# Norm chains by tile pairs, with the second half's rest moved into the stages behind them

### What is the reference?

```python
x = x + _layernorm(_L0_attn_ref(_layernorm(x), ...))
x = x + _layernorm(_L0_ffn_ref(_layernorm(x), ...))
x = x + _layernorm(_L1_attn_ref(_layernorm(x), ...))
x = x + _layernorm(_L1_ffn_ref(_layernorm(x), ...))

def _layernorm(x, axis=-1, eps=1e-05):
    m = jnp.mean(x, axis=axis, keepdims=True)
    v = jnp.var(x, axis=axis, keepdims=True)
    return (x - m) / jnp.sqrt(v + eps)
```

### Which lines change?

A new stage `chain` stands in for `norms` at all four places between and behind the layers. DVE takes tiles as their pairs are ready, adds the epsilon and makes the negated mean times rstd; POOL has only the power. Of the second half, the sums of tiles 6 and 7, their statistics, the normal tiles, the transposes and the split run later: before FFN0 in its steps 0 to 4, before attention 1 behind the first two units of projections, before the router with only the transposes behind the first product of FFN1. At two places DVE's work goes there too (`rest_later`). The first halves' normal tiles, ACT's before, are DVE's. The fillers are fewer: 16 for 36, 24 for 46, 17 for 37.

```diff
+    class Rows:
...
+        def close(self, dve, hf):
+            ts = slice(4 * hf, 4 * hf + 4)
+            dve.wait_ge(Rows.own, Rows.own_count)
+            for t in range(4 * hf, 4 * hf + 4):
+                dve.bn_aggr(mv[:, t, :], stats[:, t, :]).then_inc(Rows.own, 1)
+                Rows.own_count += 1
+            dve.wait_ge(Rows.own, Rows.own_count)
+            dve.tensor_scalar(rstd[:, ts], mv[:, ts, 1], EPS, None, ALU.add).then_inc(Rows.eps, 1)
+        def power(self, pool, hf):
+            ts = slice(4 * hf, 4 * hf + 4)
+            pool.wait_ge(Rows.eps, self.base + hf + 1)
+            pool.tensor_tensor(rstd[:, ts], rstd[:, ts], mhalf[:, ts], ALU.pow).then_inc(Rows.pow, 1)
+        def wait(self, eng, hf):
+            eng.wait_ge(Rows.pow, self.base + hf + 1)
+    def chain(tag, work, src, ready, transposed=True, keep=None, banks=(0, 1, 2, 3), turn_later=False, rest_later=False):
+        post = Rows()
+        pre = Rows() if transposed else None
...
+        class Chain(Stage):
+            x, features, kept = s_new, turned, s_keep
+            def stat(dve, t):
+                dve.wait_ge(ready, t // 2 * 2 + 2)
+                post.stat(dve, t, src(t))
+            def mean(dve, hf):
+                ts = slice(4 * hf, 4 * hf + 4)
+                post.wait(dve, hf)
+                dve.scalar_tensor_tensor(nmean[:, ts], mv[:, ts, 0], -1.0, rstd[:, ts], ALU.mult, ALU.mult)\
+                    .then_inc(Rows.mean, 1)
+            def add(dve, t):
+                dve.wait_ge(s_scaled, y0 + t + 1)
+                dve.tensor_tensor(x_res[:, t, :], x_res[:, t, :], work[:, t, :], ALU.add).then_inc(s_new, 1)
+                if transposed:
+                    dve.wait_ge(s_new, t + 1)
+                    pre.stat(dve, t, x_res[:, t, :])
+            def normal(dve, hf):
+                pre.wait(dve, hf)
+                for t in range(4 * hf, 4 * hf + 4):
+                    dve.tensor_scalar(work[:, t, :], x_res[:, t, :], mv[:, t, 0:1], rstd[:, t:t + 1], ALU.subtract, ALU.mult)\
+                       .then_inc(s_normal, 1)
...
+            def rest_adds(dve):
+                Chain.add(dve, 6)
+                Chain.add(dve, 7)
+                pre.close(dve, 1)
+            def rest_normal(dve):
+                Chain.normal(dve, 1)
+            def rest_lo(dve):
+                Chain.lo(dve, 2)
+                Chain.lo(dve, 3)
+            def vector(dve):
+                for t in range(4):
+                    Chain.stat(dve, t)
+                post.close(dve, 0)
+                Chain.stat(dve, 4)
+                Chain.stat(dve, 5)
+                Chain.mean(dve, 0)
+                Chain.stat(dve, 6)
+                Chain.add(dve, 0)
+                Chain.add(dve, 1)
+                Chain.stat(dve, 7)
+                post.close(dve, 1)
+                Chain.add(dve, 2)
+                Chain.add(dve, 3)
+                if not transposed:
+                    Chain.mean(dve, 1)
+                    for t in range(4, NT):
+                        Chain.add(dve, t)
+                    return
+                pre.close(dve, 0)
+                Chain.mean(dve, 1)
+                Chain.normal(dve, 0)
+                Chain.add(dve, 4)
+                Chain.add(dve, 5)
+                Chain.lo(dve, 0)
+                Chain.lo(dve, 1)
+                if not rest_later:
+                    Chain.rest_adds(dve)
+                    Chain.rest_normal(dve)
+                    Chain.rest_lo(dve)
+            def gpsimd(pool):
+                for rows in (post, pre):
+                    if rows:
+                        for hf in range(2):
+                            rows.power(pool, hf)
+            def turn(pe, hf):
+                pe.wait_ge(s_normal, n0 + 4 * hf + 4)
+                for c in range(NC):
+                    for i in range(4):
+                        m = pe.transpose(PS[:, banks[2 * hf + c], P * i:P * i + P], work[:, 4 * hf + i, P * c:P * c + P], ident[:])
+                    m.then_inc(turned.t, 1)
+            def scaled_by(eng):
+                eng.wait_ge(s_scaled, y0 + NT)
+            def tensor(pe):
+                if transposed:
+                    Chain.turn(pe, 0)
+                    if not turn_later:
+                        Chain.turn(pe, 1)
...
+            def rest_hi(act):
+                for k in (2, 3):
+                    Chain.hi(act, k)
+            def rest_keep(act):
+                for k in (2, 3):
+                    Chain.keep_one(act, k)
+            def scalar(act):
+                for hf in range(2):
+                    act.wait_ge(Rows.mean, mean0 + hf + 1)
+                    for t in range(4 * hf, 4 * hf + 4):
+                        act.activation(work[:, t, :], src(t), ACT.Identity, bias=nmean[:, t:t + 1], scale=rstd[:, t:t + 1])\
+                           .then_inc(s_scaled, 1)
+                if not transposed:
+                    return
+                for k in range(2):
+                    Chain.hi(act, k)
+                if keep:
+                    for k in range(2):
+                        Chain.keep_one(act, k)
+                if not rest_later:
+                    Chain.rest_hi(act)
+                    if keep:
+                        Chain.rest_keep(act)
+        return Chain
...
     stages.append(att0)
     out0 = out_projection("out0", att0, lambda pe: pe.wait_ge(s_wlo, 4), bo_st)
     stages.append(out0)
-    stages.append(between(36, 0, lambda pe: None))
+    stages.append(between(16, 0, lambda pe: None))
     work0 = sb("work0", [P, NT, D], F32, 70 * K)
-    post0 = pre_f0 = norms("to_f0", work0, bank_tile, lambda dve, hf: dve.wait_ge(out0.ready, 4 * hf + 4), keep=res_t)
+    post0 = pre_f0 = chain("to_f0", work0, bank_tile, out0.ready, keep=res_t, banks=(0, 1, 5, 6), turn_later=True, rest_later=True)
     stages.append(post0)
 
 
...
                         pe.wait_ge(s_xl, 2 * (q - 1))
                 if k >= 4:
                     pe.wait_ge(s_g, k - 3)
-                else:
+                elif k < 2:
                     pe.wait_ge(pre_f0.kept, k + 1)
+                    pe.wait_ge(pre_f0.features.lo, pre_f0.features.base + k + 1)
                 h = slice(HALF * hf, HALF * hf + HALF)
                 product(pe, PS[:, k % 4, :], lambda c: w_up_hi[:, n, c, :], lambda c: w_up_lo[:, n, c, :],
                         lambda c: xhi[:, c, h], lambda c: xlo[:, c, h], NC).then_inc(s_up, 1)
...
                 pe.wait_ge(s_glo, k + 1)
                 if n == 0 and q:
                     pe.wait_ge(s_acc, 2 * q)
+                if k == 0:
+                    pe.wait_ge(pre_f0.kept, 4)
+                    pe.wait_ge(pre_f0.features.lo, pre_f0.features.base + 4)
                 for m in range(NC):
                     mm = product(pe, PS[:, 5 + m, :], lambda c: w_dn_hi[:, n, P * m:P * m + P],
                                  lambda c: w_dn_lo[:, n, P * m:P * m + P], lambda c: g_hi[:, k % 3, :],
...
                             spread(q, e)
                 if k < NK0:
                     up(k)
+                if k == 2:
+                    pre_f0.turn(pe, 1)
                 for q in range(NQ):
                     if k == gate_slot(q):
+                        if q == 0:
+                            pre_f0.scaled_by(pe)
                         gate(q)
                 if 1 <= k <= NK0:
                     inner(k - 1)
...
                         if q >= 2:
                             act.wait_ge(s_dn, N0 * (q - 1))
                         act.activation(wt0[:, q % 2, :], PS[0:96, 7, :], ACT.Copy).then_inc(s_gE, 1)
+                if k == 4:
+                    pre_f0.rest_keep(act)
                 if k == 2:
                     act.wait_ge(s_gs, 3)
                     act.activation(g_e[:], g_w[:], ACT.Exp).then_inc(s_gx, 4)
...
                         act.wait_ge(s_sg, k - 1)
                     act.activation(h_hi[:, k % 2, :], PS[:, k % 4, :], ACT.Identity, bias=b_up[:, k % N0:k % N0 + 1])\
                        .then_inc(s_hhi, 1)
+                if k == 3:
+                    pre_f0.rest_hi(act)
                 keep_spread(k, 0)
                 q = sum_slot(k - 1)
                 if q is not None and q < 2:
...
                     for part in range(2):
                         if k == gate_part_slot(q, part):
                             gate(q, part)
+                if k == 0:
+                    pre_f0.rest_adds(dve)
+                if k == 1:
+                    pre_f0.rest_normal(dve)
+                if k == 3:
+                    pre_f0.rest_lo(dve)
                 if k in A1_SLOTS:
                     attn1_hi(dve, A1_SLOTS.index(k))
 
...
     stages.append(Ffn0)
     back0 = tokens_again("f0", xc_t, lambda pe, hf: pe.wait_ge(s_acc, 2 * NQ))
     stages.append(back0)
-    stages.append(between(46, 0, lambda pe: pe.wait_ge(s_g, NK0)))
+    stages.append(between(24, 0, lambda pe: pe.wait_ge(s_g, NK0)))
```

(128 more changed lines are left out.)

### What did one profiled run look like?

The page is one execution under the profiler, slowest core; times in us unless marked ns, Lnnn a source line. Parts: engine busy times, 40 slices in busy tenths (PEclk is TensorE's granted clock), DMA queues, the critical chain, the costliest instruction groups (busy, mean ns, idle before and its releaser), DMA issues.

```text
span 918.7 us, 14116 instructions
## 1 busy us (share of the span) xinstructions
PE 853.9 (93%) x5196; PEld 558.0 (61%) x5196; DVE 585.5 (64%) x892; ACT 466.2 (51%) x905; POOL 358.4 (39%) x448
## 2 busy tenths in 40 slices
PE   7879999999879999998899999898999999999994
PEld 5623333333668677776644443377788888888883
DVE  5689999994376777765567777355644544544444
ACT  4137888888465646632046676744433333333423
POOL 3221114420115445334245455330336555655632
PEclk9859999999999999998869999997999999999998
DMA  8877720100002000000983000000111011010001
GB/s 242 173 195 141 124 62 9 63 1 3 1 1 95 1 1 0 1 1 21 266 138 96 25 1 3 1 2 0 70 70 37 33 69 69 1 69 1 0 1 46
DMA packets 22184, 49.02 MB, mean 53 GB/s; under 512 B 5252, under 2 KB 9540, under 8 KB 20836
## 3 DMA queue, kind: packets, MB, share of 16 engines
q0 software_dynamic: 11040, 31.27, 13.7%
q1 hardware_dynamic: 10932, 16.79, 6.9%
q10 hardware_dynamic: 144, 0.07, 0.0%
HBM read 36.58 MB, written 13.63 MB: 55 GB/s over the span
## 4 chain that ended last, share of the span: by engine, by line
PE 67%; DVE 15%; ACT 6%; issue 5%; DMA 4%; POOL 2%; SPq 1%; ACTq 0%; DVEq 0%; POOLq 0%
PE PS L555 37%; PE PS L849 10%; PE PS L831 9%; DVE mx L924 6%; PE PS L800 5%; ACT pt L890 3%; DVE stats L333 2%; DMA q_t<-scr_q 1%; DVE f_g L1341 1%; PE PS L805 1%; PE PS L819 1%; ACT g_hi L1249 1%; DMA wraw<-in_w_attn 1%; PE PS L812 1%; DVE x_res L389 1%
## 5 line engine op out<-in xcount | busy, mean ns | idle before, releaser
L924 DVE TENSOR_REDUCE mx<-PS 128x2 f32<-128x1024 f32 (+1 forms) x224 | 246.6, 1109 | 38.1 <-PE PS L800 17.3
L890 ACT ACTIVATE pt<-PS 128x512 f32<-128x512 f32 x448 | 222.9, 550 | 88.5 <-PE PS L831 88.5
L1836 DVE TENSOR_TENSOR m_glo<-m_g,m_ghi 128x512 fp32r<-128x512 f32 x64 | 82.6, 1290 | 127.6 <-ACT m_ghi L1816 127.6
L849 PE MATMUL PS<-pt,vaug 128*32 128x256 f32 (+1 forms) x1664 | 140.2, 387 | 1.9 <-ACT o_t L899 0.9
L1852 POOL TENSOR_TENSOR m_sw<-m_s,wb 128x512 f32<-128x512 f32 x64 | 82.7, 1292 | 138.2 <-ACT m_s L1682 112.3
L1682 ACT ACTIVATE m_s<-PS 128x512 f32<-128x512 f32 x64 | 38.3, 598 | 166.4 <-PE PS L555 166.4
L831 PE MATMUL PS<-q_t,k_t 64*128 64x512 f32 x448 | 108.8, 481 | 7.7 <-ACT pt L890 6.2
L800 PE MATMUL PS<-k_t,q_t 64*128 64x512 f32 (+1 forms) x448 | 97.5, 432 | 9.1 <-DVE mx L924 7.1
L831 PEld LDWEIGHTS PS<-q_t,k_t 64*128 64x128 f32 x448 | 43.1, 187 | 102.0 <-ACT pt L890 83.9
L555 PE MATMUL PS<-xhi,w_hi 128*128 128x512 f32 x256 | 100.9, 394 | 0.0
L555 PE MATMUL PS<-xhi,w_lo 128*128 128x512 f32 x256 | 100.6, 393 | 0.0
(11 more groups left out here) (241 smaller groups left out, 1476.1 us busy)
## 6 DMA issues: line engine op xcount, KB each, us to landing
stage<-in_w_f POOLq DMA_DIRECT2D x7, 1536.0 KB, 7.1
k_t<-scr_k POOLq DMA_DIRECT2D x6, 512.0 KB, 6.8
stage<-in_w_f POOLq DMA_DIRECT2D x6, 512.0 KB, 3.8
k_t<-scr_k POOLq DMA_DIRECT2D x8, 256.0 KB, 4.3
scr_k<-parts SPq DMA_DIRECT2D x8, 256.0 KB, 3.8
q_t<-scr_q POOLq DMA_DIRECT2D x8, 256.0 KB, 7.7
q_t<-scr_q POOLq DMA_DIRECT2D x4, 512.0 KB, 6.2
q_t<-scr_q POOLq DMA_DIRECT2D x2, 1024.0 KB, 11.7
```

Source lines behind the costliest of these rows:

```text
L849: m = pe.matmul(PS[32 * j:32 * j + 32, 7, lo - 256 * half:256], vaug[:, kt, w:w + 32], pt[:, s % 4, par, lo:hi], start=kt == 0, stop=s + 1 ...
L890: act.activation(pt[:, s % 4, par, q0:HALF], PS[:, 4 + (2 * s + par) % 3, q0:HALF], ACT.Exp, scale=0.25).then_inc(s_e, 1)
L924: dve.tensor_reduce(mx[:, u % 4, qt:qt + 5:4, kh], PS[:, 2 * (n % 2):2 * (n % 2) + 2, 0:w], AX.X, ALU.max).then_inc(s_max, 1)
L1836: dve.tensor_tensor(m_glo[:, k % 3, :], m_g[:, k % 2, :], m_ghi[:, k % 3, :].bitcast(F32), ALU.subtract)\
```

### How long did it take before?

| what | value |
|---|---|
| time, median of 3 runs (lowest, highest) | 919.8 us (919.61, 925.29) |
| profiled execution, its time / its span | 920.87 / 918.7 us |
| PE busy | 853.9 us, 93% |
| DVE busy | 585.5 us, 64% |
| ACT busy | 466.2 us, 51% |
| POOL busy | 358.4 us, 39% |
| granted PE clock, 249 to 262 us (norms before FFN0) | 1.00 |
| granted PE clock, 402 to 421 us (norms before attention 1) | 0.88 |
| granted PE clock, 421 to 434 us (its projections) | 0.91 |
| granted PE clock, 610 to 626 us (norms before the router) | 0.96 |
| granted PE clock, 626 to 633 us (router) | 0.50 |

### What happened to the run time?

Change in run time: +1.1%.

The changed kernel takes 931.4 us (median of 4 runs, 929.61 to 933.86) against 920.0 us: 1.0112 times the time before, with a 95% interval of 1.0068 to 1.0157. It is slower by about 11 us. The profiled execution is the longest of the four, with a span of 932.1 us against 918.7 us.

The account below looks back on a forecast made before the run. It took one chain through DVE, GpSimd and ScalarE as the bound where the change acts, not PE or transfers. Gains of 1, 2.5, 1.5 us and nothing sum to 5 us: 914.8 us, 8 times in 10 between 908 and 921.

Parts of the forecast that it names:

- First products 3 to 4 us earlier at each place: Before FFN0, the second attention and the router: shorter GpSimd work and a later second half bring first products 3 to 4 us forward.
- FFN0's first steps take the same DVE work back and PE stops at the second half's transposes: 1 us stays: FFN0's start: returned DVE work and a PE stop use up most of the lead, leaving 1 us gained.
- The projections hide the rest: 2.5 us stays: Before the second attention: 12.5 us of products on PE can cover the second half's later work, leaving 2.5 us gained.
- The router: 1.5 us stays: Before the router: it needs both halves, one product passes ahead, its 6.97 us may shorten on warmer PE; 1.5 us gained.
- The other side, fewer fillers and a cold PE, 924.5 us: Projections and router: cold PE makes their 12.5 and 6.97 us grow by half, losing 9.7 us; no chance of its own.
- The last norm: nothing: The norm at the end: it has no second stage, so no gain was expected.

Follow-up runs that it names:

- the run with both edits: The changed kernel with the old numbers of fillers (36, 46, 37) and DVE's rest ahead of FFN0's own steps; 925.0 us, 1.0059 times the kernel before.

### Why was the prediction wrong?

The prediction was 914.8 us, 908 to 921, from 5 us gained; measured were 11 us lost. The main cause is FFN0's start, which was to gain 1 us and loses 4.1: its stretch went from 38.93 to 43.04 us, and the kernel before with the change at this place alone is 1.0047 times as long (1.0027 to 1.0067). Two costs share it. PE idles for 4.07 us behind the fewer fillers, and its granted clock falls to 0.50 for the transposes and the first product; and PE stands for 3.27 us in step 2 until DVE has the second half's normal tiles.

Counted from the first filler, the first product came 1.4 us earlier than before (at 11.3 us, 12.7 before), step 1's product 0.1 us later (16.0, 15.9), the product that now stands behind the second half's transposes 3.3 us later (23.75, 20.45), and the end of the stretch 4.1 us later. So the half clock took back the lead, 1.5 us, the stop put 3.2 us on top, and the rest came behind it.

The runs bear the stop out better than the clock. With the old fillers, and the stop left, the stretch was 42.88 us. With the old fillers and DVE's rest ahead of FFN0's own steps, which ends the stop, three executions took 38.49, 40.07 and 41.66 us, the longer two with the clock at about half for some microseconds. With DVE's rest early and the few fillers the one execution read took 42.84 us, at half clock for 13 us. How much of the 4.1 us each cost has on its own stays open.

- **First products 3 to 4 us earlier at each place.** Too much. They came about 3 us earlier before attention 1 (14.8 us behind the statistics against 17.7 in PE's timeline, 18.0 in the chain), 2.1 us at the router's place (20.0 us behind the output projection's transposes, where the router's first matmul stood at 22.1) and 1.4 us before FFN0. At FFN0 half clock explains at most 0.9 us of what is missing (the transposes took 1.98 us and not 1.06). The rest was never there: before the change the first product came 3.1 us behind the first half's transposes, with both halves in it; with one half alone and at full clock, as the old fillers gave it, 2.8 us. The second half's normal tiles (1.38 us) had run beside the first half's transposes and split, so to take them off the path gained 0.2 us.

- **"FFN0's first steps take the same DVE work back and PE stops at the second half's transposes: 1 us stays."** This is the step that failed. Both events were foreseen, but priced together at 2 to 3 us of a lead of 3 to 4; the lead was 1.4 us and the stop alone took 3.2. The work that DVE takes back does not fill a gap: tiles 6 and 7 with their statistics, 2.2 us long (268.62 to 270.81 us), stand between the gate's first part and the next step's `h_lo`, the normal tiles (1.38 us) behind the gate's second part, and DVE works through from 266.58 us without a pause. PE's next products stand in its queue behind those transposes. The gate's weights reach their transposes 28.0 us behind the first filler instead of 25.1, and ACT's two late copies into `res_t`, 1.20 us together, then stand ahead of the silu that PE waits for (1.12 us).

- **The projections hide the rest: 2.5 us stays.** Wrong, with a small size. The stretch is 1.56 us longer in the profile and 1.54 us with the change at this place alone, whose total does not differ measurably from before (1.0012, 0.9989 to 1.0035); unchanged, the place took 47.69 to 48.50 us in four executions. The lead goes into the second half's transposes, which now stand between products (0.8 us), a wait of 1.15 us before the first unit of the second half, and the clock at the stage's end: from 446.8 to 456.5 us PE ran at 0.50, through the last products and the 15 fillers ahead of the attention (6.42 us instead of 5.29), where before it stood near half for 4 us (0.57 from 443.2 to 447.2 us).

- **The router: 1.5 us stays.** Wrong: 2.5 us are lost. What was hoped for did happen: the router's matmuls ran warm, 1.85 and 2.03 us instead of 6.97. But the last 16 of them start 28.0 us behind the output projection's transposes (642.80 - 614.80) where all 32 started at 22.1 us (626.08 - 604.01), so the weights' transposes came no earlier (37.1 us against 37.0). With one product already spent, only one is left to cover the 17 small steps on the weights, 16 of them DVE's; PE idles for 2.67 us, and the transposes and the broadcast behind it run at 0.50 (1.91 us and 7.62 us), where before the broadcast ran at 1.00. The old fillers alone did not mend it (45.85 us against 46.44); the old norms and order at this place did (43.05 us).

- **The other side, fewer fillers and a cold PE, 924.5 us.** The way was seen, and part of the loss came by it, but for less than the 9.7 us it was priced at and mostly elsewhere. In the kernel before, the fewer fillers alone cost 0.36% (1.0018 to 1.0053; 925.1 us against 920.4 by the medians). Of that the profile shows 0.8 us at the norms and projections and a gain of 1.5 us at the router, where it was priced, 0.9 us at FFN0's start, and 3.1 us in the second attention, which was not thought of.

- **The last norm: nothing.** Right: the last stretch, with the last norm in it, differs by 0.11 us.

With the change left in only at FFN0's start, there with the old fillers and DVE's rest ahead of the steps, and at the last norm, the kernel took 918.3 us, 0.9982 times before (0.9953 to 1.0012): what was lost is regained, and a gain is too small to measure.

What stays open is the second attention. It took 154.9 us before and 157.5 us after with the same program, by a longer time at a clock of 0.50. The instructions just ahead of it do not settle it: with the new chain and the old fillers there it took 154.42 us in one execution and 157.43 in another, and with the old norms and the old fillers 154.9 to 157.5. But in all four executions with the fewer fillers ahead of the projections it took 157.5 us or more, so they may bring it about; no run changes these fillers alone. The three single places add up to 0.9% of the 1.1%; the intervals are too wide to say what the rest is.

### What carries over to other kernels?

Before work is moved off a chain into the next stage, list what that engine does there and which in-order queue waits behind it: pieces of 2.2 and 1.4 us on DVE became a stop of 3.3 us on PE. Before work is taken off a path, check that it lies on it alone: the second half's work had run beside the first half's, and 0.2 us came of it before FFN0. Cutting filler matmuls is a change of its own, to be timed by itself: here it cost 0.36% in the kernel before, most of it in the profile not where the fillers stood but in an attention behind them. When two costs run side by side, undoing one can show almost nothing (0.16 us at FFN0's start here, as the clock fell behind the stop instead), so the other has to be undone too before either is called harmless.

### What did the runs show of the hardware?

The granted clock fell to 0.50 after a single idle stretch of PE of about 4 us, and the same eight transposes took 1.98 us and not 1.06. The Trainium skill says under "TensorE: Matmul & The Clock Gate", Part 1: "the default state is throttled, and activity releases the throttle." The rows of FFN0's start agree: 0.98 over the idle window, 0.50 behind it, 1.00 again at 266.4 us.

Not expected was that the clock can stay low although PE is shown busy. Two windows of the second attention in the changed kernel:

```profile
470.00:480.00 10.00, 9.69 (x48) 4.31 (x48) 6.75 (x10) 3.54 (x11) 5.81 (x14) 0.50 0.49 98
480.00:490.00 10.00, 10.00 (x60) 4.22 (x56) 4.34 (x6) 3.45 (x9) 2.44 (x6) 0.50 1.43 218
```

PE is busy for 19.69 of 20 us, and the clock is 0.50. By the sentence quoted, activity should have released it; in these rows it did not, and the measurement decides. Before the change the clock in this attention was 0.50 as well, from its first few microseconds on, but it was back at 1.00 about 25 us behind the first scores; here it took about 34.

Nor was it expected that one program takes two times, the longer with a lower clock. The kernel that keeps only FFN0's and the last place of the change had eight runs of 917.4 to 919.1 us, all at a mean granted clock of 0.962, and two of 926.7 and 927.3 us at 0.952 and 0.948. The trace of the first of these two shows part of the difference at FFN0's start: its instructions there are those of the run with old fillers and DVE's rest ahead of FFN0's own steps (38.49 us), and it took 41.66 us.

```profile
249.98:291.64 41.66, 37.12 (x165) 30.20 (x163) 29.33 (x81) 24.28 (x43) 9.53 (x10) 0.92 0.07 24
...
262.00:266.00 4.00, 4.00 (x19) 3.77 (x18) 2.60 (x10) 0.69 (x1) 1.08 (x2) 0.52 0.02 6
```

The clock was 0.52 in these 4 us, over the end of the first product and the gate's small matmuls, with PE busy throughout; in the run with both edits it was 1.00 in the same window. In both, PE had idled for 1.81 us just before the first product.
